# A pipelined transformer block: residual one pass later, three small steps moved off GpSimd, and a greedy order of steps in place of a timetable

**Trace summary.** One profiled execution on the slowest core, in us unless ns is written; L12 is line 12 of the kernel. 1 busy time (PEld: TensorE's weight loads), 2 busy tenths in 40 slices (PEclk: granted clock), 3 DMA queues, 4 the chain that ended last, 5 costly groups with the idle time before them and its releaser, 6 DMA issues. The chain is left out here.

```text
span 4499.1 us, 113986 instructions
## 1 busy us (share of the span) xinstructions
PE 4119.4 (92%) x42176; PEld 3126.6 (69%) x42176; DVE 3271.4 (73%) x7785; ACT 2012.0 (45%) x4741; POOL 318.3 (7%) x357
## 2 busy tenths in 40 slices
PE   4799999999999999999999999999999999999997
PEld 2577776777767777777777667777677777777766
DVE  6577767777767777767777677777677777677775
ACT  4454434454444454443554444544444544435543
POOL 0000000000000000000000000000000000000000
PEclk6699989989989999989899899899899899898989
DMA  3000000000000000000000000000000000000000
GB/s 144 1 9 7 9 9 4 10 10 7 9 9 4 10 9 7 9 4 9 10 7 10 9 4 10 10 7 9 9 4 9 9 7 9 4 9 10 2 4 5
DMA packets 18667, 49.63 MB, mean 11 GB/s; under 512 B 1818, under 2 KB 13552, under 8 KB 17872
## 3 DMA queue, kind: packets, MB, share of 16 engines
q1 hardware_dynamic: 18128, 42.11, 2.8%
HBM read 35.39 MB, written 6.71 MB: 9 GB/s over the span
## 5 line engine op out<-in xcount | busy, mean ns | idle before, releaser
L848 PE MATMUL pf<-basis,w_sb 128*128 128x273 f16 x9216 | 1284.4, 295 | 34.8 <-DVE basis L1186 34.8
L858 PE MATMUL pf<-basis,w_sb 128*64 128x273 f16 x16384 | 1205.5, 293 | 16.0 <-DVE basis L1191 16.0
L848 PEld LDWEIGHTS pf<-basis,w_sb 128*128 128x128 f16 x9216 | 905.3, 100 | 380.0 <-issue 109.9
L858 PEld LDWEIGHTS pf<-basis,w_sb 128*64 128x64 f16 x16384 | 921.2, 112 | 196.3 <-issue 55.7
L1078 DVE SCALAR_TENSOR_TENSOR ps<-masks,ps 128x176 f32<-128x176 f16 (+1 forms) x1536 | 491.5, 388 | 692.2 <-PE ps L762 689.7
L944 ACT ACTIVATE pT_sb<-pt 91x384 f32<-91x384 f32 (+1 forms) x832 | 398.5, 479 | 998.8 <-PE pt L775 848.0
L1191 DVE SCALAR_TENSOR_TENSOR basis<-idx,val 128x546 f32<-128x546 f16 x1024 | 710.1, 721 | 77.3 <-PE pf L862 72.5
L933 ACT ACTIVATE probs<-ps,nmax 128x273 f32<-128x273 f32 (+1 forms) x832 | 396.9, 480 | 741.2 <-DVE nmax L1089 713.2
L775 PE MATMUL pt<-ident,probs 128*91 128x128 f32 (+1 forms) x2496 | 487.6, 309 | 115.2 <-ACT pT_sb L944 113.0
L775 PEld LDWEIGHTS pt<-ident,probs 128*91 128x91 f32 (+1 forms) x2496 | 343.3, 177 | 271.9 <-issue 254.5
L762 PE MATMUL ps<-kx,q 32*128 32x277 f32 x1536 | 326.0, 505 | 31.1 <-ACT probs L933 16.9
(11 more groups left out here) (108 smaller groups left out, 3878.8 us busy)
## 6 DMA issues: line engine op xcount, KB each, us to landing
x_sb<-xT SPq DMA_DIRECT2D x32, 588.0 KB, 3.7
w_sb<-w SPq DMA_DIRECT2D x2, 6144.0 KB, 26.4
out<-hres SPq DMA_DIRECT2D x32, 204.8 KB
h_sb<-txt SPq DMA_DIRECT2D x32, 57.8 KB
tokw_sb<-tok_w SPq DMA_DIRECT2D x1, 576.0 KB
wqkv_sb<-wqkv SPq DMA_DIRECT2D x1, 432.0 KB
masks<-mask_in SPq DMA_DIRECT2D x1, 160.0 KB
wproj_sb<-wproj SPq DMA_DIRECT2D x1, 144.0 KB
```

Source lines behind the costliest of these rows:

```text
L848: mm = nc.tensor.matmul(pf[b][:, 0:N], w, x, start=(c == 0 and n_ == 0), stop=(c == 23 and n_ == 2))
L858: nc.tensor.matmul(pf[m][side, 0:N], w[:, side], x, start=first_mm, stop=last_mm)
```

**Timings so far.**

| | value |
|---|---|
| time, median of 3 runs | 4500.44 us (4499.85 to 4501.22) |
| profiled execution, its own time | 4500.92 us |
| span of its trace | 4499.1 us |
| TensorE matmul busy | 4119.4 us (92%) |
| VectorE busy | 3271.4 us (73%) |
| ScalarE busy | 2012.0 us (45%) |
| GpSimd busy | 318.3 us (7%) |

**Task.**

```python
h = concatenate([einsum('bnd,hd->bnh', patches(x, 16), W) + b, txt], axis=1)     # (32, 273, 192)
h = h + attention(layernorm(h), qkv_w, proj_w, proj_b, rpe_w)   # softmax(q k + bias) v, 12 heads of 16
h = h + ffn(layernorm(h), w1, w2)

def kan_layer(x, w):                         # w1: (512, 192, 16), w2: (192, 512, 16)
    basis = bspline_basis(x)                 # (N, D, 16), degree 3, range -4 to 4
    return einsum('ndk,odk->no', basis, w)
```

**Change tried.** Six things change together. `res` moves from the end of the pass to the front of the next one, with a part of its own in `tasks`, and a last pass B+1 is added for it. `qs` (the queries of the 17 tokens without a position, spread by head) moves from GpSimd to VectorE. So does the first step of the root in both layer norms (variance plus epsilon). The GpSimd copy of 64 columns of z (`lnb` on GpSimd) goes: where one transpose brought 64 columns and their copy to 128 partitions, two matmuls by the identity now write 64 partitions each. The evacuation of k moves from VectorE to ScalarE. The table `PLACE` and `placed` go, and every pass takes its order from `plan_body`.

```diff
-EVAC_BY = {"rT": "dve", "proj": "dve", "q": "act", "k": "dve", "v": "act", "zT": "act"}
+EVAC_BY = {"rT": "dve", "proj": "dve", "q": "act", "k": "act", "v": "act", "zT": "act"}
-BACK_KINDS = ("keep", "prep", "low", "half", "slot", "hidden", "ffn_out", "res")
+BACK_KINDS = ("keep", "prep", "low", "half", "slot", "hidden", "ffn_out")
...
-        add("dve", ("ln", 1), 1.2, 1.25, *[("dve", ("proj", m)) for m in range(NT)])
-        add("pool", ("ln", 1), 1.4, 1.45, ("dve", ("ln", 1)))
+        add("dve", ("ln", 1), 1.4, 1.45, *[("dve", ("proj", m)) for m in range(NT)])
+        add("pool", ("ln", 1), 1.0, 1.1, ("dve", ("ln", 1)))
         add("dve", ("lnb", 1), 0.95, 1.0, ("pool", ("ln", 1)), ("pe", ("yT", NT - 1)) if has_pre else None)
-        add("pool", ("lnb", 1), 0.8, 0.85, ("dve", ("lnb", 1)))
         for n in range(NT):
-            job(("zT", n), 0.2, 0.22, ("dve", ("lnb", 1)), ("pool", ("lnb", 1)))
+            job(("zT", n), 0.3, 0.22, ("dve", ("lnb", 1)))
...
-            add("pool", ("qs", n), 0.36, 0.4, ("act", ("q", n)), ("pe", ("pair", 2 * HALF_PAIRS - 1)) if has_front else None)
+            add("dve", ("qs", n), 0.25, 0.3, ("act", ("q", n)), ("pe", ("pair", 2 * HALF_PAIRS - 1)) if has_front else None)
...
-                    first = [before("act", ("ffn_out", 0)), before("dve", ("res", NT - 1))] if k == 0 else []
+                    first = [before("act", ("ffn_out", 0)), ("dve", ("res", NT - 1))] if k == 0 else []
                     add("pe", ("half", k), 1.45, 1.5, ("dve", ("slot", g, k)), *first)
...
+    if has_res:
         for n in range(NT):
-            add("pe", ("res", n), 0.32, 0.42, ("act", ("ffn_out", 0)), ("act", ("hidden", HB - 1)),
-                ("dve", ("res", n - 2)) if n >= 2 else None, ("act", ("yT", NT - 1)) if has_pre else None)
-            add("dve", ("res", n), 0.3, 0.35, ("pe", ("res", n)), ("pool", ("keep", 0)))
+            add("pe", ("res", n), 0.32, 0.42, before("act", ("ffn_out", 0)), ("dve", ("res", n - 2)) if n >= 2 else None)
+            add("dve", ("res", n), 0.3, 0.35, ("pe", ("res", n)), before("pool", ("keep", 0)))
...
+        whole = (True, True, True, False, True)
-        plans[True, True, True, False] = placed(True, True, True, False)
+        plans[whole] = plan_body(*whole)
...
+                    elif step[0] == "res":
+                        back(i - 2, step)
...
                 elif kind == "zT":
                     eng.wait_ge(s_ln[1], i * N_LN + 6 + t + 1)
-                    eng.wait_ge(s_dup, i * NT + t + 1)
-                    for c in range(2):
-                        mm = nc.tensor.transpose(dst[:, TT * c:TT * c + TT], z[:, t, P * c:P * c + P],
-                                                 ident[0:TT, 0:TT])
+                    nc.tensor.transpose(dst[:, 0:TT], z[:, t, 0:P], ident[0:TT, 0:TT])
+                    for side in (slice(0, 64), slice(64, P)):
+                        mm = nc.tensor.matmul(dst[side, TT:2 * TT], z[:, t, P:C], ident[0:TT, 0:TT], start=True, stop=True)
                     mm.then_inc(s_job[kind], 1)
...
+                elif kind == "k":
+                    act(kx[:, t, 0:SKIP], src[0:HC, 0:SKIP], ACT.Identity, bias=rpe_sb[:, 7:8]).then_inc(s_half, 1)
+                    act(kx[:, t, SKIP:N], src[0:HC, SKIP:N], ACT.Identity, bias=rpe_sb[:, 3:4]).then_inc(s_evac[kind], 1)
...
+                    ve.tensor_scalar(rstd[:, t, :], mv[:, t, :, 1], EPS, None, ALU.add).then_inc(s_var[t], 1)
...
-                    gp.tensor_scalar(rstd[:, t, :], mv[:, t, :, 1], EPS, 1.0, ALU.add, ALU.mult).then_inc(s_var[t], 1)
...
-                        gp.tensor_copy(z[:, m, C:256], z[:, m, P:C]).then_inc(s_dup, 1)
```

More of the change, by code:

```diff
@@ L167, with tasks @@
 VAL_AT = (0, 2, 3, 1)
-def tasks(has_pre, has_front, has_back, has_split):
+def tasks(has_pre, has_front, has_back, has_split, has_res):
     t = {}
@@ L192, in tasks @@
     if has_back:
-        add("pool", ("keep", 0), 0.7, 0.7, before("dve", ("proj", NT - 1)), before("dve", ("res", NT - 1)))
+        add("pool", ("keep", 0), 0.7, 0.7, before("dve", ("proj", NT - 1)),
+            ("dve", ("res", NT - 1)) if has_res else None)
     if has_front:
@@ L198, in tasks @@
             us = pair_tiles(w)
-            first = [("act", ("scores", us[-1] - 2))] if w else [before("act", ("zT", NT - 1)), before("dve", ("k", 1)),
+            first = [("act", ("scores", us[-1] - 2))] if w else [before("act", ("zT", NT - 1)), before("act", ("k", 1)),
                                                                   before("act", ("v", NT - 1))]
             if len(us) == 1:
-                first.append(before("pool", ("qs", att_tile(us[0])[0])))
+                first.append(before("dve", ("qs", att_tile(us[0])[0])))
             add("pe", ("pair", w), 0.72 if len(us) == 2 else 0.6, 0.82 if len(us) == 2 else 0.75, *first)
@@ L226, in tasks @@
             t["dve", ("proj", n)][2].append(("pool", ("hb", 0)))
-        add("dve", ("ln", 1), 1.2, 1.25, *[("dve", ("proj", m)) for m in range(NT)])
-        add("pool", ("ln", 1), 1.4, 1.45, ("dve", ("ln", 1)))
+        add("dve", ("ln", 1), 1.4, 1.45, *[("dve", ("proj", m)) for m in range(NT)])
+        add("pool", ("ln", 1), 1.0, 1.1, ("dve", ("ln", 1)))
         add("dve", ("lnb", 1), 0.95, 1.0, ("pool", ("ln", 1)), ("pe", ("yT", NT - 1)) if has_pre else None)
-        add("pool", ("lnb", 1), 0.8, 0.85, ("dve", ("lnb", 1)))
         for n in range(NT):
-            job(("zT", n), 0.2, 0.22, ("dve", ("lnb", 1)), ("pool", ("lnb", 1)))
+            job(("zT", n), 0.3, 0.22, ("dve", ("lnb", 1)))
             t["act", ("zT", n)][2].extend([before("dve", ("prep", 0, "d1")), before("act", ("prep", 0, "a11")),
-                                           before("pe", ("res", NT - 1))])
+                                           ("pe", ("res", NT - 1)) if has_res else None])
     if has_pre:
@@ L239, in tasks @@
             add("dve", ("tok", n), 0.3, 0.35, ("pe", ("tok", n)), ("pool", ("hb", 0)) if has_front else None)
-        add("dve", ("ln", 0), 1.2, 1.25, *[("dve", ("tok", m)) for m in range(NT)])
-        add("pool", ("ln", 0), 1.4, 1.45, ("dve", ("ln", 0)))
+        add("dve", ("ln", 0), 1.4, 1.45, *[("dve", ("tok", m)) for m in range(NT)])
+        add("pool", ("ln", 0), 1.0, 1.1, ("dve", ("ln", 0)))
         add("dve", ("lnb", 0), 0.95, 1.0, ("pool", ("ln", 0)), before("act", ("zT", NT - 1)))
@@ L245, in tasks @@
             add("act", ("yT", n), 0.22, 0.32, ("pe", ("yT", n)), before("pe", ("v", NT - 1)))
-        for kind, t_, us, evac_us in (("q", 2, 0.95, 0.75), ("k", 2, 0.95, 0.54), ("v", NT, 0.68, 0.25)):
+        for kind, t_, us, evac_us in (("q", 2, 0.95, 0.75), ("k", 2, 0.95, 0.62), ("v", NT, 0.68, 0.25)):
             for n in range(t_):
@@ L251, in tasks @@
                 else:
-                    t["act" if kind == "q" else "dve", (kind, n)][2].append(
+                    t["act", (kind, n)][2].append(
                         ("pe", ("pair", 2 * HALF_PAIRS - 1)) if has_front else None)
         for n in range(2):
-            add("pool", ("qs", n), 0.36, 0.4, ("act", ("q", n)), ("pe", ("pair", 2 * HALF_PAIRS - 1)) if has_front else None)
+            add("dve", ("qs", n), 0.25, 0.3, ("act", ("q", n)), ("pe", ("pair", 2 * HALF_PAIRS - 1)) if has_front else None)
     if has_split:
@@ L302, in tasks @@
             ("dve", ("prep", 0, "d1")) if has_front else None, ("act", ("prep", 0, "a11")) if has_front else None)
+    if has_res:
         for n in range(NT):
-            add("pe", ("res", n), 0.32, 0.42, ("act", ("ffn_out", 0)), ("act", ("hidden", HB - 1)),
-                ("dve", ("res", n - 2)) if n >= 2 else None, ("act", ("yT", NT - 1)) if has_pre else None)
-            add("dve", ("res", n), 0.3, 0.35, ("pe", ("res", n)), ("pool", ("keep", 0)))
+            add("pe", ("res", n), 0.32, 0.42, before("act", ("ffn_out", 0)), ("dve", ("res", n - 2)) if n >= 2 else None)
+            add("dve", ("res", n), 0.3, 0.35, ("pe", ("res", n)), before("pool", ("keep", 0)))
     for k, (us, ready, needs) in t.items():
-        t[k] = (us, ready, [n for n in needs if n is not None])
+        t[k] = (us, ready, [n for n in needs if n is not None and (n[0] == "before" or n in t)])
     return t
@@ L362, in plan_body @@
     return sorted(at, key=lambda k: (at[k], str(k)))
[L365 to L420, removed]
@@ L423, in placed @@
[L423 to L435, removed]
 def build(nc, xT, txt, tok_w, tok_b, wqkv, wproj, proj_b, rpe, w1, w2, ident_in, mask_in, small_in, sel_in, out):
@@ L473, in build @@
         rstd = sb("rstd", [TT, 2, NT])
-        z = sb("z", [TT, NT, 256])
+        z = sb("z", [TT, NT, C])
         yT = sb("yT", [HC, 2, N])
@@ L544, in build @@
         s_qs = sem("s_qs")
-        s_dup = sem("s_dup")
         s_keep = sem("s_keep")
@@ L624, in cols @@
             return slice(TT * t, TT * t + TT)
+        whole = (True, True, True, False, True)
         plans = {which: plan_body(*which) for which in (
```

(70 more changed lines are left out.)

**Effect.** Run time went up by 2.5%.

The changed kernel takes 4612.73 us (median of four runs, 4612.38 to 4613.66) where the kernel before takes 4500.15 us: a ratio of 1.025, 95% interval 1.0233 to 1.0268. It is slower by 113 us, where 34 us of gain was forecast and 4545 us was the upper end of the range.

What follows compares the result with a forecast made beforehand. TensorE was taken to bound the loop, busy about 127 of roughly 136.5 us a pass. Savings of 3 us less 0.3, 1.1 and 0.5 gave -1.1 us over 30 passes, about -33 us: 4466 us, range 4385 to 4545.

Steps and rivals of the forecast that it cites:

- The price of losing the timetable: Middle of the pass, where attention waits for ScalarE: greedy order replacing the timetable charged as a loss of 0.5 us.
- The steps off GpSimd: Transposes of z: qs on VectorE and no copy save about 3 us a pass; extra small matmuls cost 0.3 us.
- the wait for GpSimd that I priced: Transposes of z waiting for GpSimd: 67.9 us, 2.3 us in each of 30 passes, expected to go.
- The residual one pass later: Before the first half slot: one or two basis slots between the three residual additions on VectorE add 1.1 us.
- The wait for the copy of the FFN output: Residual waiting for ScalarE's copy of the FFN output, 52.2 us in the run: expected to hardly shrink.
- The way to the slower side that I named: Bias step before residual additions, or attention scattered worse: 2.5 us new idle, net +1 us a pass, 4530; slower 0.36.

**Why the prediction was wrong.**

The main cause of the 113 us is the greedy order on the new steps. With the same steps and the old timetable the kernel takes 4403.34 us, so the moves of work are worth 96 us of gain and the order costs 209 us. Added up the other way, always under the greedy order: the order on the old steps costs 32 us (4531.83), all moves but the residual's 8 us more (4540.19), and the residual's new place the other 72.5 us.

**The price of losing the timetable: the step that failed.** The forecast was a gain of 1.1 us a pass, in which the loss of the timetable was charged with 0.5 us, as it looked like a light refinement of the greedy order. The order cost 1.1 us a pass on the old steps (4531.83 against 4499.29 us, in 30 full passes) and 7.2 us a pass on the new ones (209 us in the 29 passes of the loop). The price of an order belongs to the list of steps it orders and can't be carried from one list to another. What carried it here was above all the middle of the pass, where TensorE waits for the spline preparation of the second layer, and the slots behind it: in the traces the middle is 3.3 us longer than with the timetable and the second-layer stretch 2.0 us. The greedy pass runs the three embedding steps, the only dense work that is free there, within 11 us; then TensorE has attention alone, stops several times and falls to the low clock; and score pair 11 goes ahead of second-layer slots whose bases are ready. The embedding steps moved later alone gave back 81 us, the first two slots moved earlier 64 us, and pair 11 behind two slots 49 us. The last two overlap, as moving the slots earlier also puts pair 11 behind them; how the first adds to them was not run. How the rest of the 209 us divides was not measured.

**The steps off GpSimd: 3 us a pass less 0.3 for extra small matmuls, right for the timetable and worth nothing in the new order.** With the timetable and all moves except the residual the kernel takes 4402.38 against 4499.17 us, 3.2 us a pass; what k on ScalarE has of this was not run apart. But the wait for GpSimd that I priced (67.9 us in all) belonged to the old order. The greedy order on the old steps has no such wait, since it transposes z 7 us after the copy; there the same moves took the kernel from 4531.83 to 4540.19 us. I added a saving read in one order to a cost read in the other. The reading of the cause was inexact as well: the 3.82 us that GpSimd spends on `qs` in a pass of the kernel before are two instructions, one of 0.35 us and one of 3.50.

**The residual one pass later: +1.1 us a pass, wrong in both orders.** With the timetable, which leaves it nearly where it was, its place is worth 0 (4403.34 against 4402.38 us). Under the greedy order it costs 72.5 us, 2.4 a pass. What I looked at, a basis slot between the residual additions, is in the trace: 3.6 us from the last low part to the first half slot, against 1.78, so 1.8 us more and not 1.1. Putting the additions first, the third matmul earlier and the copy of the FFN output ahead of the last value step left the kernel at 4613.34 us, because the third residual matmul then waited 0.85 us for an addition that had become late. So the turn, as far as that reordering could mend it, was not where the time went; it left the additions behind the last low part, where the kernel before has two of them ahead of it, and that order was not run. By its code the greedy pass picks by earliest start and then by longest remaining path, and taking the residual from the end of the pass shortens the path behind the second-layer preparation and slots, but not the one behind score pair 11, which slips ahead of the slots, half a pass away. It does so in pass 1 of the changed kernel too, which has no residual at all, so the slip comes of what left the end of the pass and not of what came to its head. Undoing that one slip gives 49 of the 72 us.

**The wait for the copy of the FFN output "should hardly shrink": it doubled.** It went from 52.2 to 108.7 us, 3.49 us in a loop pass. With the residual in the next pass nothing in the same pass needs the copy, so the greedy pass put it last on ScalarE. That was readable from `tasks` before the run.

**The way to the slower side that I named: +1 us a pass, 4530 us.** Its first half, a bias step ahead of the residual additions, didn't happen; VectorE's order has the additions first. Its second half, attention scattered worse, is what happened, at nearly four times the size I gave it: 113 us in place of 30.

The clock is a part of every one of these sums. In the middle of one pass (busy time of TensorE, weight loads, VectorE, ScalarE and GpSimd, then the granted clock, DMA share and GB/s), first before, then after:

```profile
2412.23:2437.59 25.36, 21.88 (x175) 15.12 (x173) 19.82 (x45) 20.11 (x47) 0.00 (x0) 0.73 0.05 15
```

```profile
2331.72:2359.65 27.93, 22.33 (x194) 14.89 (x194) 22.84 (x54) 20.22 (x47) 0.00 (x0) 0.77 0.06 22
```

Both middles run partly at 1.2 GHz (granted 0.73 and 0.77). The difference is what follows: the kernel before ends its middle warm, with a first slot of 1.18 us, and the kernel after ends it cold, with two slots of 2.04 and 2.03 us. The clock isn't the whole of it: with the first two slots moved earlier they still start at the low clock (2.04 us), and 64 us came back all the same. The Trainium skill, "TensorE: Matmul & The Clock Gate", Part 1, says that the clock is set by how busy TensorE has been recently. This case's traces agree: it fell behind the stops between attention steps and came back behind dense matmuls.

**What to carry to other kernels.**

A change of the order and a change of the steps have to be priced together or run apart. A stall seen in one order can be absent in the next, and a greedy list schedule can answer a small edit at one end of a pass with a bad placement at the other. Where a bottleneck engine must wait for a chain on other engines, keep its dense, independent work for the end of that wait, so that it leaves the wait at full clock, and look for ready work that its fixed order holds back.

**What the runs showed of the hardware.**

The second qs on GpSimd takes ten times as long as the first in each of the 30 full passes of the kernel before. Durations on GpSimd in one pass of the kernel before (shortest, median, longest in ns), and what VectorE did meanwhile:

```profile
L1261 POOL TENSOR_TENSOR qs<-q,small x2: 353/1926/3499, 2339.6 to 2339.9; 96x102 f32<-96x102 f32 x2
```

```profile
2340.53 2.63 DVE L1191 SCALAR_TENSOR_TENSOR basis<-idx,val 128x546 f32<-128x546 f16 x4
```

It began at 2339.9, while VectorE was writing z, and ended at about 2343.4, just behind VectorE's four basis instructions (until 2343.16). In the greedy order on the old steps no qs took over 0.38 us; there VectorE writes k beside it, or begins to write z just behind its start, and writes no basis. The Trainium skill, "SBUF — State Buffer", section "SBUF: two separate sides", says that a VectorE instruction with two inputs in SBUF and a GpSimd instruction that reads SBUF take a shared pair of ports one at a time, for a whole instruction, and that the other blocks. The row agrees for the basis instructions, if a run of them on VectorE can hold GpSimd off through all of them. In its first 0.6 us, though, only the writes of z ran beside it, and no run here took either away to prove it.

I had also not expected passes of one length only. In the kernel after all 23 passes measured lie between 139.92 and 139.96 us, and so do those with the turn reordered (139.91 to 139.97), while those of the kernel before spread by 0.15 us (136.46 to 136.61) and those of the other kernels by 0.9 us and more (131.3 to 133.2 with the timetable on the new steps). The mechanism is open.
